# The front of an expert-sorted sequence kernel: fills, first index and small products in another order

## The chip, the cores and the metric

One core of a Trainium2 chip runs the whole program. The metric is the time on the device of one execution, in microseconds (us), as the median of several runs. Engines are called PE (matrix products), DVE (vector), ACT (scalar), POOL (GpSimd) and SP (the engine whose queue issues the weights' DMAs).

## What is computed

The input x has 128 sequences of 32 tokens of 128 features. Each sequence has two angles, an expert of 8, a domain of 16 and a safety score. Four stages follow each other:

```
x: pairs of features are rotated, (0,1) by theta and (2,3) by phi
x: h = gelu(x @ Wi[e] + bi[e]); o = h @ Wo[e] + bo[e]; y = layernorm(o + x) * gamma[e] + beta[e]
x: hid = gelu(x @ down); out = hid @ W[domain] (or hid, if the domain is out of range) + emb; layernorm(up(out) + x)
x: x + strength(sequence) * (x @ basis @ ... @ resp + biases), with basis from Gram-Schmidt of U and V
```

## The kernel before

**Sorting and windows.** The sequences are sorted by expert into W = 38 windows of four slots (Q = 4), each window with one expert, and a window's 128 rows are four sequences of 32 tokens. Ten blocks (NB) of four windows (WB = 4) are gathered from x by POOL's indirect DMAs, each of 256 KB (`gather`, L259). The order of the sequences comes from the front: DVE makes one-hot tables of the experts (`oh1r`, `oh1`, L517 and L519), PE turns them into ranks and starts (L811 to L815), DVE into places (`place_t` L553 for the first KA = 2 blocks, `place` L569 for all), PE into indices (L820), DVE into integers (`gi`, L563), and POOL gathers the rows. The angles take the same way into the table `tr` of each row's sines and cosines (L831 to L837, L373).

**A block's turn.** `turn_a` (ACT, L357) scales the two halves of a gathered block, `turn_b` (DVE, L602) adds the other part of the rotation in four steps, `x_turn` (PE, L850) transposes, `x_T` (ACT, L366) copies out of PSUM.

**A window.** Four products of the first layer (`to_hidden`, L860, products on L869), GELU on ACT (L415), four products of the second with the residual and the bias (`to_tokens`, L874, products on L883), statistics on DVE (L636, L643), variance and its power on POOL (L283, L286), the normalized y on DVE (L655), its transpose on PE two to four windows later (`turn`, L887) and its scaling into batch order on ACT (`to_order`, L397). All f32 products on PE are recorded as two pieces each.

**Weights.** SP loads wi and wo of each window (256 KB each) into rings of four buffers (NWI), wi when the first layer of four windows before is done, wo when its second layer is. It issues in program order. At w = 9 it also waits for `dG`, the 512 KB of domain matrices that POOL gathers (L293), and writes them to DRAM; at w = 13, 17, 21 and 25 it reads parts of them back:

```
                after(sp, "mm2_done", w - NWI + 1)
                ld(sp, wo[:, w % NWI, :], ...)
                if w == 9:
                    sp.wait_ge(s["dG_done"], 16)
                    ld(sp, dw_dram, dG[:, :], "dwd_done")
```

**The elimination loop.** Gram-Schmidt of U and V runs beside the windows as an elimination on Z (64 x 64), one column a window for A = 32 windows: DVE shuffles a row (L640), POOL takes a power (L274) and masks a column (L277), and DVE does four steps (L659 to L667). It starts from the products of U and V with themselves (`gram_mm`, L846).

**Batch order.** The products of `by_order` (L917) give the domain of each batch position (`e2g_i`, from which dG is gathered), the output row numbers and the score. DVE takes them out of PSUM (L622 to L629), PE spreads the row numbers (`rows_out`, L931), DVE makes `row_i` and `saf` (L671, L672).

**Order of work.** Every engine's program is written out by hand in one order, and semaphores are its only ties to the others, so an instruction that waits holds all behind it on its engine. `keep_warm` (L797) and `keep_busy` (L803) are products of zeros that fill waits of PE: 512 columns of f32, and 128 columns of f32.

Of the kernel before, what the change touches and what calls it, by code (L numbers as in the profile page):

```python
# [5 lines left out]
def cond_seq_program(nc, x, expert1_col, expert1_row, expert2_col, angles, l1_w,  # L6
# [5 lines left out]
    B, S, D = x.shape  # L12
# [39 lines left out]
    with ctx:  # L52
# [192 lines left out]
        def _(pool):  # L245
# [25 lines left out]
            for w in range(W + 2):  # L271
# [18 lines left out]
                if w == 3:  # L290
# [48 lines left out]
        def _(act):  # L339
# [17 lines left out]
            def turn_a(k):  # L357
# [4 lines left out]
                act.activation(parts4(xr, k % 2)[:, :, 0:2], parts4(xg, k)[:, :, 0:2], ACT.Copy, scale=tr[:, k, 4:5])  # L362
# [14 lines left out]
            act.activation(vecW[:, 0:IC + 1, :].rearrange("p c w -> p (c w)"), bk[4][:, 0:(IC + 1) * W], ACT.Copy)  # L377
            act.activation(vecW[:, IC + 1, :], bk[4][:, (IC + 1) * W:(IC + 2) * W], ACT.Identity, bias=upb)\
# [14 lines left out]
            act.wait_ge(s["vec_done"], 1)  # L393
# [12 lines left out]
            for w in range(W + 1):  # L406
# [93 lines left out]
        def _(dve):  # L500
            def split3(k, full, rest, parts):
# [10 lines left out]


# [38 lines left out]
            n = KA * WB * Q  # L552
            dve.tensor_scalar(place_t[:, :, :], const("slots")[:, 0:n].rearrange("p (n o) -> p n o", o=1).broadcast_to([B, n, SO]),  # L553
                              at[:, 0:1], at[:, 1:2], ALU.subtract, ALU.is_equal).then_inc(s["place_done"], 1)
# [4 lines left out]
            dve.tensor_tensor(base[:, 2:3], base[:, 1:2], base[:, 0:1], ALU.subtract).then_inc(s["base_done"], 1)  # L559
            dve.wait_ge(s["ang_d"], 2)  # L560
            dve.tensor_scalar(ang[:, 6:8], ang[:, 2:4], float(3.14159265358979 / 2), None, ALU.add).then_inc(s["ang_e"], 1)
            dve.wait_ge(s["gi_mm"], 1)
            dve.tensor_scalar(gi[:, 0:KA], bk[3][:, 0:KA], const("octet"), None, ALU.add).then_inc(s["gi_done"], 1)  # L563
# [5 lines left out]
            dve.tensor_scalar(place[:, :], const("slots"), at[:, 0:1], at[:, 1:2], ALU.subtract, ALU.is_equal)\  # L569
               .then_inc(s["place_done"], 1)  # L570
            dve.wait_ge(s["trig_done"], 1)
            dve.tensor_scalar(ang[:, 6:8], ang[:, 8:10], -1.0, None, ALU.mult).then_inc(s["nst_done"], 1)
# [5 lines left out]
            dve.wait_ge(s["slot_mm"], 1)  # L578
            for tile, rows_, m in ((of_slot, NP, "in_block"), (of_last, NSB - NP, "in_last")):
                v = bk[1][0:rows_, 0:7] if m == "in_block" else bk[1][0:rows_, 7:14]  # L580
                dve.tensor_tensor(tile[0:rows_, :, :], v.rearrange("p (o c) -> p o c", o=1).broadcast_to([rows_, NB, 7]),
                                  const(m, rows_).rearrange("p (k o) -> p k o", o=1).broadcast_to([rows_, NB, 7]), ALU.mult)\
                   .then_inc(s["of_slot_done"], 1)
# [37 lines left out]
            dve.wait_ge(s["sorted_mm"], 1)  # L621
            dve.tensor_copy(e2g_i[:, :], bk[6][:, 200:201]).then_inc(s["e2g_done"], 1)  # L622
# [171 lines left out]
        def _(pe):  # L794
# [55 lines left out]
            def x_turn(k):  # L850
# [3 lines left out]
                if k == 3:  # L854
                    pe.wait_ge(s["bias_done"], 1)
# [325 lines left out]
```

## Time and profile before

| what | value |
|---|---|
| runs of the kernel before | 154.85, 155.05, 156.25 us; median 155.05 |
| the profiled execution, own time | 155.93 us |
| its span | 154.1 us |
| PE busy | 144.1 us, 93% |
| DVE busy | 111.4 us, 72% |
| ACT busy | 100.6 us, 65% |
| POOL busy | 96.7 us, 63% |
| moved by DMA | 27.99 MB, mean 182 GB/s |

The span runs from the first to the last recorded instruction, and the execution's own time is 1.8 us longer. Times in the rows are microseconds from the span's start. A row of a timeline has start, duration, engine, line, operation, output and inputs; in brackets stands how long the engine was idle before it and for what. A row of the chain of waits has start and length of a piece of work, merged where the same work follows itself. A busy PE is not a PE at its peak.

### The profile page before, as it was taken

The page shows a single profiled execution, that of the slowest core. Times are in us where ns is not written, and L with a number is a line of the kernel's source. Part 1 is how long each engine was busy: PE and PEld are TensorE (multiplying, and loading weights), DVE is VectorE, ACT ScalarE, POOL GpSimd, SP SyncE. Part 2 cuts the span into 40 slices and gives each one's busy share as a digit, 9 for nine tenths or more (in the row PEclk, how much of TensorE's full clock was granted, in tenths as well). Part 3 has the DMA queues.
Part 4 walks back from the last instruction along what each step waited for, and adds up shares of the span by engine and source line. Part 5 has one row for each costly group of instructions (what it writes and reads, how often), then busy time and mean ns, then how long its engine had stood idle before and what let it go on. Part 6 is the DMA issues. An engine that isn't in the chain of part 4 may idle for free.

```text
span 154.1 us, 5073 instructions
## 1 busy us (share of the span) xinstructions
PE 144.1 (93%) x1633; PEld 132.2 (86%) x1633; DVE 111.4 (72%) x534; ACT 100.6 (65%) x309; POOL 96.7 (63%) x199
## 2 busy tenths in 40 slices
PE   6999999999999999998999999999998999997770
PEld 3589999999999999998999999998776688886660
DVE  0759367797978978787987989865155777789950
ACT  3044186587687878868687786866558886666610
POOL 4253055878687877878778777333136668878642
PEclk9999999999999999999999999999999999999999
DMA  4628596699989899798988867730000000211223
GB/s 87 243 70 275 182 318 186 224 304 334 355 286 249 296 258 307 243 257 309 250 276 287 264 212 243 257 115 1 4 0 4 4 4 2 77 68 68 102 106 136
DMA packets 18156, 27.99 MB, mean 182 GB/s; under 512 B 6425, under 2 KB 6866, under 8 KB 18130
## 3 DMA queue, kind: packets, MB, share of 16 engines
q1 hardware_dynamic: 16076, 21.90, 44.2%
q0 software_dynamic: 1584, 5.24, 10.6%
q10 hardware_dynamic: 470, 0.53, 1.1%
q8 instruction: 13, 0.21, 0.6%
q14 instruction: 13, 0.11, 0.2%
HBM read 25.02 MB, written 2.65 MB: 179 GB/s over the span
## 4 chain that ended last, share of the span: by engine, by line
PE 78%; DMA 7%; issue 4%; ACT 3%; POOL 2%; DVE 2%; SPq 1%; POOLq 1%; ACTq 0%; DVEq 0%
PE bank L869 20%; PE bank L883 20%; DMA wi<-in_l_w 7%; PE bank L1018 4%; PE bank L857 3%; PE bank L1052 3%; PE bank L806 3%; PE bank L1028 3%; PE bank L800 2%; ACT y L460 2%; PE bank L1009 2%; PE bank L878 2%; PE bank L891 2%; PE bank L842 2%; PE bank L997 1%
## 5 line engine op out<-in xcount | busy, mean ns | idle before, releaser
L415 ACT ACTIVATE hT<-bank,vecW 128x128 f32<-128x128 f32 x152 | 43.4, 374 | 3.8 <-PE bank L869 3.7
L869 PE MATMUL bank<-xT,wi 128*128 128x128 f32 x304 | 42.5, 285 | 0.6 <-DMA wi<-in_l_w 0.5
L883 PE MATMUL bank<-wo,hT 128*128 128x128 f32 x304 | 42.7, 284 | 0.0
L869 PEld LDWEIGHTS bank<-xT,wi 128*128 128x128 f32 x304 | 38.7, 199 | 1.0 <-DMA wi<-in_l_w 1.0
L883 PEld LDWEIGHTS bank<-wo,hT 128*128 128x128 f32 x304 | 37.5, 195 | 0.5
L274 POOL TENSOR_TENSOR gsv<-Zp,phalf 64x1 f32<-64x1 f32 x32 | 22.8, 714 | 18.4 <-DVE Zp L640 18.3
L402 ACT ACTIVATE x1T<-bank,vecW 128x128 f32 x38 | 17.5, 461 | 18.3 <-PE bank L891 18.2
L286 POOL TENSOR_TENSOR rstd<-ve,mhalf 128x1 f32<-128x1 f32 x38 | 21.0, 552 | 3.2
L606 DVE SCALAR_TENSOR_TENSOR xr<-xg,tr,xr 128x128 f32<-128x128 f32 x40 | 16.6, 427 | 0.7 <-ACT xr L363 0.6
L655 DVE TENSOR_SCALAR y<-bank,mv,rstd 128x128 f32<-128x128 f32 x38 | 15.1, 398 | 0.6 <-POOL rstd L286 0.6
L262 POOL DMA_INDIRECT xg<-in_x,gi x10 | 10.5, 1048 | 7.8 <-DVE gi L563 4.3
L309 POOL TENSOR_TENSOR ln2s<-ln2s,mhalf 128x4 f32<-128x4 f32 x8 | 8.2, 1024 | 10.5 <-DVE ln2s L749 10.5
L737 DVE BATCH_NORM_STATS2 bst<-bank 128x6 f32<-128x128 f32 x32 | 7.1, 286 | 9.6 <-PE bank L1018 9.6
L636 DVE BATCH_NORM_STATS2 bst<-bank 128x6 f32<-128x128 f32 x38 | 10.9, 286 | 3.3 <-PE bank L883 3.3
L460 ACT ACTIVATE y<-bank,ln2s 128x128 f32<-128x128 f32 x32 | 12.0, 458 | 1.0 <-POOL ln2s L312 1.0
L283 POOL TENSOR_SCALAR ve<-mv 128x1 f32<-128x1 f32 x38 | 7.3, 192 | 7.2 <-DVE mv L643 7.2
L659 DVE TENSOR_SCALAR gsv<-gsv 64x1 f32<-64x1 f32 x32 | 4.7, 145 | 9.2 <-POOL gsv L274 6.2
L322 POOL DMA_INDIRECT out<-x2k,row_i x8 | 8.4, 1048 | 4.2 <-DVE x2k L730 3.5
L891 PE MATMUL bank<-cst,y 128*128 128x128 f32 x38 | 10.8, 283 | 0.0
L878 PE MATMUL bank<-cst,xT 128*128 128x128 f32 x38 | 10.5, 277 | 0.0
L667 DVE SCALAR_TENSOR_TENSOR Z<-Zp,gsv,Z 64x64 f32<-64x64 f32 x32 | 8.9, 277 | 1.1
L664 DVE TENSOR_SCALAR gsv<-gsv 64x1 f32<-64x1 f32 x32 | 8.5, 265 | 1.2
(214 smaller groups left out, 272.2 us busy)
## 6 DMA issues: line engine op xcount, KB each, us to landing
wi<-in_l_w SPq DMA_DIRECT2D x38, 256.0 KB, 3.6
wo<-in_l_w SPq DMA_DIRECT2D x38, 256.0 KB, 3.5
prm<-in_params SPq DMA_DIRECT2D x1, 852.5 KB, 5.4
dw_by_batch<-dG SPq DMA_DIRECT2D x1, 512.0 KB, 5.0
dW<-dw_by_batch SPq DMA_DIRECT2D x4, 128.0 KB, 4.4
cst<-in_const_f ACTq DMA_DIRECT2D x1, 193.5 KB, 5.5
cst<-in_const_f ACTq DMA_DIRECT2D x1, 182.0 KB, 2.6
xg<-in_x,gi POOLq DMA_INDIRECT x10, 4.3
```

The lines of the kernel that those rows point to most:

```text
L274: pool.tensor_tensor(gsv[:, 0:1], Zp[:, w:w + 1], phalf[0:2 * A, :], ALU.pow)\
L286: pool.tensor_tensor(rstd[:, p:p + 1], ve[:, p:p + 1], mhalf[:, 0:1], ALU.pow)\
L402: act.activation(x1T[:, :, bass.ds(at_w, Q * SO)], T1[:, 0:NP].rearrange("p (g k) -> p g k", g=G), ACT.Identity, scale=vecW[:, IC, w:w + 1 ...
L415: act.activation(hT[:, w % 2, c * NP:(c + 1) * NP], half(w, c), ACT.Gelu, bias=vecW[:, c, w:w + 1]).then_inc(s["gelu_done"], 1)
L460: last = act.activation(y2[:, p, g * D:(g + 1) * D], UP[p][:, g * D:(g + 1) * D], ACT.Identity, scale=ln2s[:, r, 1, g:g + 1], bias=ln2s[:, ...
L606: dve.scalar_tensor_tensor(parts4(xr, k % 2)[:, :, o], parts4(xg, k)[:, :, i_], tr[:, k, c:c + 1], parts4(xr, k % 2)[:, :, o], ALU.mult, A ...
L636: dve.bn_stats(bst[:, v % 2, :], OT[v % 3][:, 0:NP]).then_inc(s["bst_done"], 1)
L655: dve.tensor_scalar(y1[:, u % NY, :], OT[u % 3][:, 0:NP], mv[:, u % 2, 0:1], rstd[:, u % 2:u % 2 + 1], ALU.subtract, ALU.mult).then_inc(s[ ...
L869: last = mm(half(w, c), wi[:, w % NWI, c * D:(c + 1) * D], xT[:, w, :], start=True, stop=True)
L878: mm(OT[w % 3][:, 0:NP], xT[:, w, :], ident, is_transpose=True, start=True, stop=False)
L883: last = mm(OT[w % 3][:, 0:NP], hT[:, w % 2, c * NP:(c + 1) * NP], wo[:, w % NWI, c * D:(c + 1) * D], start=False, stop=(c == IC - 1))
L891: pe.transpose(T1[:, 0:NP], y1[:, w % NY, :], ident).then_inc(s["y1T_done"], 1)
```

## The change

- POOL fills `brow3`, `in_group` and `rb3` before it waits for the constants and copies `row`.
- `place_t` is made in two halves, each with its own product and its own integer index, so the first gather waits for the first alone. `place` stands ahead of them on DVE. The window tables (`ohw`) and SP's table come behind the indices, and the slots' products and `of_slot` stand ahead of those of the windows.
- PE runs one `keep_warm` and not two; three places of `keep_busy` are gone, and one stands now between `x_turn(0)` and the first window. `keep_busy` has 512 columns of bf16.
- DVE's turn of a block starts after ACT's first half.
- The products of U and V, and those for gamma and beta (`affine`), stand behind the first layer of window 0, with their copies on ACT behind the turn of block 1.
- `by_order` stands behind window 3's step on PE, its five operations on DVE at w = 4; `rows_out` at w = 5 and its two operations at w = 6. Their PSUM is now bank 7, which the blocks' transposes use as well, so `x_turn(2)` waits for them.
- POOL gathers dG at w = 5 and not at w = 3. SP's program is the same.

On POOL, at w = 3, there stood in the kernel before (gsv is the elimination loop, ve and rstd are a window's statistics, the last row is w = 4):

```order
L274 TENSOR_TENSOR gsv<-Zp,phalf 64x1
L277 TENSOR_TENSOR gsv<-Z,cst 64x1
L283 TENSOR_SCALAR ve<-mv 128x1
L286 TENSOR_TENSOR rstd<-ve,mhalf 128x1
L293 DMA dG<-in_dom_w,e2g_i 128x1024
L274 TENSOR_TENSOR gsv<-Zp,phalf 64x1
```

and now, at w = 5:

```order
L274 TENSOR_TENSOR gsv<-Zp,phalf 64x1
L277 TENSOR_TENSOR gsv<-Z,cst 64x1
L283 TENSOR_SCALAR ve<-mv 128x1
L286 TENSOR_TENSOR rstd<-ve,mhalf 128x1
L262 DMA xg<-in_x,gi 128x512
L293 DMA dG<-in_dom_w,e2g_i 128x1024
L274 TENSOR_TENSOR gsv<-Zp,phalf 64x1
```

The gather of dG moved two windows back and stands directly behind a block's gather. On SP, at w = 9 and 10, in both kernels (ISA rows are register steps; the wait for dG stands ahead of dG's write):

```order
L174 ISA
L174 DMA wo<-in_l_w 128x512
L174 DMA dw_by_batch<-dG 128x1024
L174 ISA
L174 DMA wi<-in_l_w 128x512
```

Nothing moved there: the loads of window 10 stay behind dG's write. On PE, from the vector products to the second window's first layer, in the kernel before (L842 the vectors, L846 U and V, L806 fillers, L857 the transposes of block 0, L924 to L928 by batch order, L869 the first layer):

```order
L842 MATMUL bank<-ohw,prm 128x38 x6
L846 MATMUL bank<-prm 32x32 x2
L806 MATMUL bank<-zeros 128x128 x2
L857 MATMUL bank<-cst,xr 128x128 x4
L924 MATMUL bank<-by_id,order_t 128x1
L925 MATMUL bank<-by_id,order 128x2
L926 MATMUL bank<-order,by_id 18x128
L928 MATMUL bank<-prm 32x1 x4
L869 MATMUL bank<-xT,wi 128x128 x4
L934 MATMUL bank<-of_pos,cst 128x16
L869 MATMUL bank<-xT,wi 128x128 x4
```

and now (L850 the vectors, L819 fillers, L884 the transposes, L896 the first layer, L862 U and V):

```order
L850 MATMUL bank<-ohw,prm 128x38 x4
L819 MATMUL bank<-brow 128x512 x2
L884 MATMUL bank<-cst,xr 128x128 x4
L819 MATMUL bank<-brow 128x512 x2
L896 MATMUL bank<-xT,wi 128x128 x4
L862 MATMUL bank<-prm 32x32 x2
L850 MATMUL bank<-ohw,prm 128x38 x2
L896 MATMUL bank<-xT,wi 128x128 x4
```

The products of U and V, two of the six vector products and the batch-order products left the stretch ahead of the first layer.

The diff, cut to what the list speaks of:

```diff
@@ POOL
-            pool.wait_ge(s["ld_const"], 16)
-            pool.tensor_copy(ang[:, 12:13], const("row")).then_inc(s["row_done"], 1)
             pool.memset(brow3[:, :, :], 0.0)
             pool.memset(in_group[:, :, :, :], 0.0)
             pool.memset(rb3[:, :], 0.0).then_inc(s["pad_zero"], 1)
+            pool.wait_ge(s["ld_const"], 16)
+            pool.tensor_copy(ang[:, 12:13], const("row")).then_inc(s["row_done"], 1)
...
-                pool.wait_ge(s["gi_done"], 1 if k < KA else 2)
+                pool.wait_ge(s["gi_done"], min(k, KA) + 1)
...
-                if w == 3:
+                if w == 5:
                     pool.wait_ge(s["e2g_done"], 1)
                     pool.indirect_dma_start(dG[:, :], None, dom_w,
@@ ACT
-                act.activation(parts4(xr, k % 2)[:, :, 0:2], parts4(xg, k)[:, :, 0:2], ACT.Copy, scale=tr[:, k, 4:5])
+                act.activation(parts4(xr, k % 2)[:, :, 0:2], parts4(xg, k)[:, :, 0:2], ACT.Copy, scale=tr[:, k, 4:5])\
+                   .then_inc(s["rot_a"], 1)
...
                 if w == 0:
                     turn_a(1)
+                    act.wait_ge(s["vec_mm"], 2)
+                    act.activation(vecW[:, IC, :], bk[5][:, 128:128 + W], ACT.Copy)
+                    act.activation(vecW[:, IC + 1, :], bk[5][:, 128 + W:128 + 2 * W], ACT.Identity, bias=upb)\
+                       .then_inc(s["vec_done"], 1)
@@ DVE
-                dve.wait_ge(s["rot_a"], k + 1)
+                dve.wait_ge(s["rot_a"], 2 * k + r // 2 + 1)
...
+                if w == 4:
+                    dve.wait_ge(s["sorted_mm"], 1)
+                    dve.tensor_copy(e2g_i[:, :], bk[7][:, 200:201]).then_inc(s["e2g_done"], 1)
...
+                if w == 6:
+                    dve.wait_ge(s["pos_mm"], 1)
+                    dve.tensor_scalar(row_i[:, :], bk[7][:, 400:400 + 2 * NQ:2], const("octet"), None, ALU.add)
+                    dve.tensor_copy(saf[:, 2, :], bk[7][:, 401:400 + 2 * NQ:2]).then_inc(s["sorted_done"], 1)
@@ PE
-                    mm(bk[0][:, 0:NP], zeros[:, 0:NP], zeros[:, 0:NP], start=True, stop=True)
+                    mm(bk[0][:, :], brow3[:, 0, :], brow3[:, 0:4, :].rearrange("p i n -> p (i n)"), start=True, stop=True)
...
-            keep_warm(2)
+            keep_warm(1)
...
+                if k == 2:
+                    pe.wait_ge(s["sorted_done"], 1)
...
             x_turn(0)
-            by_order()
+            keep_busy(2)
...
                 if w == 0:
-                    rows_out()
+                    gram()
+                    affine()
+                if w == 2:
+                    pe.wait_ge(s["vec_done"], 2)
...
+                if w == 3:
+                    by_order()
+                if w == 5:
+                    rows_out()
```

## Rows read from the trace of the kernel before

**Rows 1.** The page, granted clock of PE in 40 slices, in tenths of full.
```profile
PEclk9999999999999999999999999999999999999999
```

**Rows 2.** Chain of waits, 0 to 50 us: start, length, what.
```profile
6.68 1.15 PE bank L806 x4
...
12.20 2.71 PE bank L842 x12
...
17.16 0.22 PE bank L924 x2
...
18.41 2.01 PE bank L869 x8
...
24.30 0.89 PE bank L869 x8
...
37.19 5.29 DMA wi<-in_l_w
```

**Rows 3.** Timeline of all engines, 0 to 22 us.
```profile
3.55 0.94 POOL L255 MEMSET brow<- 128x1024 bf16 x1
...
3.77 1.08 DVE L517 TENSOR_SCALAR oh1r<-e1r_i,cst 24x128 f32<-24x128 int32 x1
...
9.04 1.14 POOL L262 DMA_INDIRECT xg<-in_x,gi  x1 [4.26 <-DVE gi L563]
...
12.53 0.53 ACT L362 ACTIVATE xr<-xg,tr 128x256 f32<-128x256 f32 x1
...
13.50 1.51 DVE L606 SCALAR_TENSOR_TENSOR xr<-xg,tr,xr 128x128 f32<-128x128 f32 x4
...
17.20 0.60 ACT L369 ACTIVATE xT<-bank 128x512 f32<-128x512 f32 x1 [1.75 <-PE bank L857]
...
18.50 0.16 DVE L622 CAST e2g_i<-bank 128x1 int32<-128x1 f32 x1 [2.39 <-PE bank L928]
...
19.08 0.21 DVE L640 STREAM_SHUFFLE Zp<-Z 64x64 f32<-64x64 f32 x1
...
21.94 0.48 DVE L606 SCALAR_TENSOR_TENSOR xr<-xg,tr,xr 128x128 f32<-128x128 f32 x1 [0.57 <-ACT xr L363]
```

**Rows 4.** Timeline of SP's queue, 18 to 60 us.
```profile
35.71 0.33 SPq L174 DMA_DIRECT2D wo<-in_l_w  x1
36.08 0.43 SPq L174 DMA_DIRECT2D dw_by_batch<-dG  x1
37.19 0.34 SPq L174 DMA_DIRECT2D wi<-in_l_w  x1
```

**Rows 5.** Waits of PE, 0 to 100 us: total, times, longest.
```profile
PE bank L869 <- DMA wi<-in_l_w: 0.5, 1, 0.5
```

**Rows 6.** Timeline of POOL, 18 to 60 us.
```profile
29.17 1.03 POOL L293 DMA_INDIRECT dG<-in_dom_w,e2g_i  x1 [0.16 <-issue]
...
34.11 1.03 POOL L262 DMA_INDIRECT xg<-in_x,gi  x1 [0.17 <-issue]
```

**Rows 7.** Timeline of DVE, 18 to 46 us, shuffles of windows 4, 5 and 6.
```profile
29.18 0.21 DVE L640 STREAM_SHUFFLE Zp<-Z 64x64 f32<-64x64 f32 x1
...
31.94 0.21 DVE L640 STREAM_SHUFFLE Zp<-Z 64x64 f32<-64x64 f32 x1
...
34.12 0.21 DVE L640 STREAM_SHUFFLE Zp<-Z 64x64 f32<-64x64 f32 x1
```

**Rows 8.** Tile dG, 0 to 42 us, its gather at 29.17.
```profile
DMA to landing us min/median/max: 6.3/6.3/6.3
```

**Rows 9.** Tile wi, 0 to 42 us.
```profile
DMA to landing us min/median/max: 2.6/3.4/5.3
```

**Rows 10.** Tile xg, 9 to 9.5 us, the first gather alone.
```profile
DMA to landing us min/median/max: 3.4/3.4/3.4
```

**Rows 11.** Timeline of all engines, 88 to 92 us, y of window 26.
```profile
88.49 0.40 DVE L655 TENSOR_SCALAR y<-bank,mv,rstd 128x128 f32<-128x128 f32 x1
88.94 0.14 PEld L891 LDWEIGHTS bank<-cst,y 128*128 128x128 f32 x1
```

More of the change, by code:

```diff
@@ L376, in _ @@
             act.wait_ge(s["ld_prm"], 16)
[L377 to L378 removed]
+            act.activation(vecW[:, 0:IC, :].rearrange("p c w -> p (c w)"), bk[4][:, 0:IC * W], ACT.Copy)\
                .then_inc(s["vec_done"], 1)
@@ L550, in _ @@
             dve.wait_ge(s["at_done"], 1)
-            n = KA * WB * Q
-            dve.tensor_scalar(place_t[:, :, :], const("slots")[:, 0:n].rearrange("p (n o) -> p n o", o=1).broadcast_to([B, n, SO]),
-                              at[:, 0:1], at[:, 1:2], ALU.subtract, ALU.is_equal).then_inc(s["place_done"], 1)
+            for k in range(KA):
+                n = slice(k * WB * Q, (k + 1) * WB * Q)
+                dve.tensor_scalar(place_t[:, n, :],
+                                  const("slots")[:, n].rearrange("p (n o) -> p n o", o=1).broadcast_to([B, WB * Q, SO]),
+                                  at[:, 0:1], at[:, 1:2], ALU.subtract, ALU.is_equal).then_inc(s["place_done"], 1)
             dve.wait_ge(s["ang_d"], 1)
@@ L815, in _ @@
             mm(bk[6][:, 0:2], oh1r[0:E1, :], base[0:E1, 0:2], start=True, stop=True).then_inc(s["at_mm"], 1)
[L816 to L818 removed]
             for k in range(KA):
[L820 to L823 removed]
+                pe.wait_ge(s["place_done"], k + 1)
+                mm((bk[3], bk[7])[k][:, 0:1], place_t[:, k * WB * Q:(k + 1) * WB * Q, :].rearrange("p n o -> p (n o)"),
+                   const("row"), start=True, stop=True).then_inc(s["gi_mm"], 1)
+            pe.wait_ge(s["row_done"], 1)
+            pe.wait_ge(s["place_done"], KA + 1)
+            pe.wait_ge(s["nst_done"], 1)
+            mm(bk[1][:, 0:7], place[:, 0:NP], ang[:, 6:13], start=True, stop=True)
+            mm(bk[1][0:NSB - NP, 7:14], place[:, NP:NSB], ang[:, 6:13], start=True, stop=True).then_inc(s["slot_mm"], 1)
             pe.wait_ge(s["ohw_done"], 1)
@@ L838, in _, with vectors, gram, affine @@
                 .then_inc(s["tr_mm"], 1)
+            def vectors(c, at_):
+                rows_c = bi_s[:, c * D:(c + 1) * D] if c < IC else (g_s, be_s)[c - IC]
+                return mm(at_, rows_c, ohw[0:E1, 0, 0:W], start=True, stop=True)
             pe.wait_ge(s["ld_prm"], 16)
-            for c in range(IC + 2):
-                rows_c = bi_s[:, c * D:(c + 1) * D] if c < IC else (g_s, be_s)[c - IC]
-                last = mm(bk[4][:, c * W:(c + 1) * W], rows_c, ohw[0:E1, 0, 0:W], start=True, stop=True)
+            for c in range(IC):
+                last = vectors(c, bk[4][:, c * W:(c + 1) * W])
             last.then_inc(s["vec_mm"], 1)
-            pe.wait_ge(s["gi_done"], 1)
-            for m in range(2):
-                last = mm(bk[3][A * m:A * m + A, 0:A], uv_s[:, m * A:(m + 1) * A], uv_s[:, m * A:(m + 1) * A], start=True, stop=True)
-            last.then_inc(s["gram_mm"], 1)
             keep_busy(2)
+            def gram():
+                pe.wait_ge(s["gi_done"], 1)
+                for m in range(2):
+                    last = mm(bk[3][A * m:A * m + A, 0:A], uv_s[:, m * A:(m + 1) * A], uv_s[:, m * A:(m + 1) * A],
+                              start=True, stop=True)
+                last.then_inc(s["gram_mm"], 1)
+            def affine():
+                pe.wait_ge(s["ew_done"], 2)
+                for c in (IC, IC + 1):
+                    last = vectors(c, bk[5][:, 128 + (c - IC) * W:128 + (c - IC + 1) * W])
+                last.then_inc(s["vec_mm"], 1)
             def x_turn(k):
```

74 lines of the change are left out of this document (31 added, 43 removed).

## The prediction

> **What bounds the kernel now.** I read the page first: PE shows work in 93% of the span (the table above), so what has to be asked is which of its work and waits in the first 45 us can go, and who takes over. The granted clock is full in every slice [rows 1], yet the chain of waits [rows 2] gives eight pieces of the first layer 2.01 us at 18.41 and 0.89 us at 24.30. The first is what 1.2 GHz gives and the second what 2.4 GHz gives. PE had been busy since 1.3 us when it changed, so the window blocks start on the slow clock today.
>
> Then I read the timeline of the front [rows 3]: the path to the first block is ids, ranks, first index, gather (issued at 9.04), turn on ACT (12.53) and DVE (13.50 to 15.01), transposes, copy out (17.20, 0.60), first layer. PE holds everything up on top: six vector products (2.71 us) and fillers stand ahead of the transposes, and the products by batch order from 17.16 on stand ahead of the first layer at 18.41 [rows 2].
>
> Last, by engine: behind the front two other chains run almost as slow as PE. One is the weights. SP waits in order, and window 10's weights are its fourth act in a tight place: the load of wo for window 9 at 35.71, then the wait for dG, the write of dG at 36.08, then wi at 37.19 [rows 4], which lands 5.29 us later, at 42.48, with PE waiting [rows 2, 5]. At best such a load takes 2.6 us [rows 9], so the DMA engines are loaded there. dG was gathered by POOL at 29.17 [rows 6] and landed after 6.3 us [rows 8], at 35.5: 0.2 us ahead of the SP's need. There is no slack on that wait. The other is the elimination loop (DVE shuffle, POOL power, four DVE steps): 2.18 us a window, 2.76 where POOL issued a gather ahead of its power [rows 7]. PE needs about 2.2. Late in the loop PE's transpose waits for it: y is written from 88.49 to 88.89 and PE loads it at 88.94 [rows 11].
>
> **The front, part by part.** Zero fills: DVE's one-hot operation takes 1.08 us while POOL's fill of brow runs from 3.55 to 4.49 [rows 3]. With the fills ahead of the constants POOL is idle then. Such an operation on 24 partitions takes some 0.3 us, so 0.75 us goes (bounds 0 and 1.08 less 0.2, 0.9).
>
> First index alone: the filler of four pieces ahead of its product, 1.15 us [rows 2], goes, the comparison that makes it is halved, and one product of two remains. Part of the filler lay under DVE's comparison. I take 0.4 us (bounds 0 and 1.15). The first gather then starts at 9.04 - 0.75 - 0.4 = 7.9 and lands after 3.4 us [rows 10] at 11.3. The transform table is earlier still, since a filler and the window products no longer stand ahead of it, so ACT turns at 11.35 and not 12.53.
>
> Half a turn at a time: DVE starts after ACT's first half (0.53) and no longer after both: 11.9, and with 1.51 us ends at 13.4, against 15.01. Transposes as before, some 1.15 from loading to the last, 14.6; copy 0.6, 15.2. The two wide fillers behind the transposes are bf16 and 512 columns; no row has that. Four f32 pieces of 128 columns take 1.15 us, so one takes 0.29; I take 0.45 each, 0.9 in all (bounds 0.3 and 1.8), which ends at 15.5, hardly behind the copy. The two ahead of the transposes lie in the wait for DVE. Four vector products are 2.71 x 4/6 = 1.8 us and end ahead of them. So the first layer starts at about 15.4, against 18.41: 3.0 us earlier (2.0 to 3.5).
>
> What comes back into PE's row: the gram products, at most 0.3; two vector products, 2.71 x 2/6 = 0.9; the products by batch order, 18.41 - 17.16 = 1.25 on the slow clock, more with their loading, and some 0.8 on the fast one. The row products only move. That is 1.9 us, and leaves 1.1. The clock: if it rises as long after the blocks' start as today, nothing changes; each first-layer group that it makes fast saves 1.12 us. I count 0.1, for 1.2 in all, and keep 0 and 1.5. The third transpose block now waits for the sorted rows on DVE. DVE is late there (below), for about 0.6 us, but this is covered by what follows. PE would be ready for window 10 at 42.48 - 0.5 (its wait today, [rows 5]) - 1.2 = 40.8.
>
> **What the change does to POOL and SP.** The gather of dG moves from window 3 to window 5 in POOL's order, and there it stands behind the gather for block 4. SP's order is the same: write of dG between window 9 and window 10. When does POOL get there? The loop cannot start until gram is done: 15.4 + 2.0 + 0.3, and Z's two copies 0.35, so its first shuffle is at 18.05, against 19.08 [rows 3]. From there to window 4's shuffle it took 10.1 us, 29.18 - 19.08. Now DVE's wait of 0.57 us for ACT's turn of block 1 goes, and the five sorting operations, 19.08 - 18.50 = 0.6, come in at window 4 [rows 3]; the two row copies leave window 0, which gives a little more. That is 10.0, so 28.0. Window 5 follows 2.18 later, as dG's issue is gone from window 3: 30.2. From window 5's shuffle (31.94) to the gather at 34.11 is 2.17, and one such issue takes 1.03 [rows 6, 7]. So the gather for block 4 is at 32.4, and dG at 33.4: 4.2 us later than today, with everything else 1.2 us earlier.
>
> Queued behind POOL's two gathers is window 6's power, so the loop loses another 0.5 us there. Queued behind SP's wait for dG are its write and then every load of weights from window 10 on, and PE waits for those.
>
> dG's landing: 6.3 us is the one row for it; the first xg gather, half the bytes on quiet engines, took 3.4. SP has issued all that it may by 34.5, so the engines empty. I take 5.3: 38.7. From dG's write to wi of window 10 is 37.19 - 36.08 = 1.1 us: 39.9. wi took 5.29 there, and 2.6 at best [rows 2, 9]. It has dG's write ahead of it but little else, and I take 3.6: 43.5. PE is ready at 40.8 and waits 2.7 us. Against 42.48 today that is +1.0. Behind it nothing of the program changed, and the weights that follow are issued every 0.55 us. PE's late waits for the loop shrink, since the loop is now ahead of PE: -0.2.
>
> The Trainium skill, "DMA: Bandwidth & Descriptors", section on issuing engines, says that DMAs issued by scalar, sync and gpsimd all run on the same 16 engines and interleave. By it a dG gather issued 1 us behind another gather shares with it and with SP's last loads; that is an argument for the 6.3 and not the 5.3, and would make the sum +2.0 and not +1.0. The trace agrees: dG took 6.3 us among SP's loads, and the first gather 3.4 on quiet engines [rows 8, 10].
>
> **The sum.** +1.0 - 0.2 = +0.8 us. The profiled execution took 155.93 us for a span of 154.1, so it would be 156.7; the median of the runs is 155.05, 0.9 below the profiled one, and with the same +0.8 that is 155.9 us. Ends of the unknown costs: dG issued at 32.8 and landing after 4.4 (the quiet gather's 3.4 and 1.0 for the other half of the bytes), wi after 2.6, gives 41.0, hardly a wait of PE at all, and -1.7 with the last term; dG issued at 33.8, landing after 6.3, and wi after 5.3 gives 46.6, which is +3.9.
>
> **Rivals.** First, the front's gain survives: dG or wi comes back fast enough that PE never waits at window 10. Then PE's 1.2 and the 0.5 of today's wait count, -1.7 us, 153.35, or as far as -2.5 with an early clock. For it: the engines are idle while SP waits. Against it: PE is ready 7.4 us after dG's issue, 1.2 of it goes between the two, and 6.2 remain for dG and wi together, and the rows have 6.3 and 5.29.
>
> Second, slower: the wait is the full one. Both transfers take what they take today, 33.4 + 6.3 + 0.1 + 1.1 + 5.3 = 46.2, +3.7 less 0.2: 158.55. From 9.6 us for the two together, against my 8.9, the kernel is slower by over 1%. For it: these are the only rows for these two transfers. Against it: in them the engines were full with loads that SP, waiting, can't issue now. The rule of the Trainium skill above speaks for this rival.
>
> Third, the elimination loop binds: dG comes in time, but PE's lead of 1.2 us runs up against y. The loop is ahead by 1.2 us at window 4, less 0.5 for the double gather and 0.3 for the row operations at window 6, plus 0.6 for dG's old place: 1.0 at best, against PE's 1.7. PE's late waits [rows 11] then come back and take the difference. Time 155.05 - 1.0 = 154.05; it decides once PE is more than 1.0 us ahead of today. Against it: a wait at window 10 lets the loop catch up, as above.
>
> **Chances.** Forecast (a wait at window 10 that eats the gain and a bit more): 0.52. Slower by the full wait: 0.25. Gain survives: 0.10. Loop binds: 0.13. A measurement of this kernel can tell about 1% from no change. Below 153.5 lies the first rival's better half and a bit of the third: 0.08. Above 156.6 lie the slower rival and a quarter of the forecast's own spread, 0.12: 0.37. Within 1%: 0.55. The range leaves out about a tenth on each side: 153.8 to 158.3.
>
> **What would show it.** After the change: DVE's one-hot operation at 0.3 us; the first gather near 7.9; the first layer at 15.4; dG's issue at 33.4 directly behind an xg gather; SP with nothing issued between about 34.5 and 38.7; a wait of PE for wi of some 2.7 us, ending near 43.5, and the longest of the trace. If dG's issue is right and PE's wait is under 1 us, my transfer times are wrong. If the first layer isn't before 16.5, the front is. If the wait is there and the end is still earlier than before, then the work behind window 10 was not bound by PE, and the whole reading fails.

## The result and the profile after

The changed kernel takes 159.15 us (median of 5 runs, 157.23 to 160.01), the kernel before, run beside it, 155.85 (5 runs, 154.85 to 157.09). The ratio is 1.0188, 95% interval 1.0124 to 1.0252: slower by 1.9%, with 1.2 to 2.5 inside the interval. Forecast were 155.9 us and a range of 153.8 to 158.3. All ratios here leave out runs over 1.5% above the same kernel's fastest, in this case two of the changed kernel's five, so that the ratio can be smaller than the distance of the medians.

The profiled execution is the quickest of the five: 157.23 us for a span of 155.4, 1.3 us over the profiled one of before. So the profile shows 1.3 us of the loss, and the runs show 2 us more that this execution does not have. Both have to be found.

The front did what was forecast. Timeline of all engines of the changed kernel, 3 to 22 us (columns: start, length, engine, line, operation, tiles, count, idle before and what ended it), against [rows 3]:

```profile
3.78 0.27 DVE L530 TENSOR_SCALAR oh1r<-e1r_i,cst 24x128 f32<-24x128 int32 x1
...
7.70 1.15 POOL L262 DMA_INDIRECT xg<-in_x,gi  x1 [4.11 <-DVE gi L579]
...
11.47 0.52 ACT L362 ACTIVATE xr<-xg,tr 128x256 f32<-128x256 f32 x1 [1.16 <-DMA xg<-in_x,gi]
...
15.48 2.05 PE L896 MATMUL bank<-xT,wi 128*128 128x128 f32 x8
...
18.14 0.21 DVE L657 STREAM_SHUFFLE Zp<-Z 64x64 f32<-64x64 f32 x1
...
20.25 1.51 DVE L618 SCALAR_TENSOR_TENSOR xr<-xg,tr,xr 128x128 f32<-128x128 f32 x4
20.41 1.78 POOL L274 TENSOR_TENSOR gsv<-Zp,phalf 64x1 f32<-64x1 f32 x1 [1.15 <-DVE Zp L657]
```

One-hot 0.27 us, first gather at 7.70, first layer at 15.48 against 18.41 [rows 2]: 2.9 us earlier. The last two rows hold what the forecast did not have: POOL's power for window 1 takes 1.78 us beside DVE's turn. In the kernel before, the same power began ahead of the turn and took 0.56 (timeline of all engines, 20 to 24 us):

```profile
21.45 0.56 POOL L274 TENSOR_TENSOR gsv<-Zp,phalf 64x1 f32<-64x1 f32 x1 [1.25 <-DVE Zp L640]
...
21.94 1.55 DVE L606 SCALAR_TENSOR_TENSOR xr<-xg,tr,xr 128x128 f32<-128x128 f32 x4 [0.57 <-ACT xr L363]
```

Then POOL, timeline of the same kernel, 32 to 36 us, against [rows 6], and SP's queue, 33 to 44 us, against [rows 4]:

```profile
32.66 1.03 POOL L262 DMA_INDIRECT xg<-in_x,gi  x1 [0.17 <-issue]
33.99 0.94 POOL L293 DMA_INDIRECT dG<-in_dom_w,e2g_i  x1 [0.30 <-issue]
34.95 0.60 POOL L274 TENSOR_TENSOR gsv<-Zp,phalf 64x1 f32<-64x1 f32 x1
```

```profile
35.04 0.33 SPq L174 DMA_DIRECT2D wo<-in_l_w  x1
39.84 0.33 SPq L174 DMA_DIRECT2D dw_by_batch<-dG  x1
40.85 0.34 SPq L174 DMA_DIRECT2D wi<-in_l_w  x1
41.38 0.33 SPq L174 DMA_DIRECT2D wo<-in_l_w  x1
```

dG is issued 4.8 us later than before, right behind a gather. It lands after 5.8 us, the larger of the two DMAs in this row (the changed kernel's tile dG, 0 to 45 us; the other is the write): 33.99 + 5.8 = 39.8, where SP goes on:

```profile
DMA to landing us min/median/max: 3.3/4.6/5.8
```

SP issues nothing for 4.8 us, then the write and window 10's wi, 3.66 us later than before. PE, timeline 39 to 47 us, and PE's waits, 5 to 100 us (total, times, longest), against [rows 5]:

```profile
39.48 1.06 PE L896 MATMUL bank<-xT,wi 128*128 128x128 f32 x8
...
40.64 1.11 PE L910 MATMUL bank<-wo,hT 128*128 128x128 f32 x8
44.32 1.16 PE L896 MATMUL bank<-xT,wi 128*128 128x128 f32 x8 [2.57 <-DMA wi<-in_l_w]
...
46.98 1.06 PE L896 MATMUL bank<-xT,wi 128*128 128x128 f32 x8
```

```profile
PE bank L896 <- DMA wi<-in_l_w: 2.8, 2, 2.6
PE bank L884 <- DVE xr L618: 0.7, 1, 0.7
```

The start of each window's first layer, read off the two timelines, says where the time goes:

| first layer of window | before | after | after - before |
|---|---|---|---|
| 0 | 18.34 | 15.48 | -2.86 |
| 3 | 26.57 | 24.79 | -1.78 |
| 4 | 28.58 | 27.59 | -0.99 |
| 9 | 40.14 | 39.48 | -0.66 |
| 10 | 42.52 | 44.32 | +1.80 |
| 31 | 90.66 | 91.95 | +1.29 |
| 37 | 103.78 | 105.07 | +1.29 |

The products moved behind window 0's first layer (U and V, two of the vector products) take 1.1 us back before window 1, the products by batch order 0.8 at window 4, small things 0.3 up to window 9, and the wait of 2.6 us turns a lead of 0.66 into a lag of 1.80. Behind it 0.5 us comes back by window 31.

### The profile page after: what moved, and what is told of

Its sections match the earlier page's. It is cut to its first block, busy times and chain, and to the rows that moved or that the text cites. A ratio compares the mean times of both kernels' runs of the same rounds, so it can differ in the third digit from the quotient of the medians.

```text
span 155.4 us, 5055 instructions
## 1 busy us (share of the span) xinstructions
PE 140.8 (91%) x1621; PEld 127.9 (82%) x1621; DVE 111.2 (72%) x536; ACT 100.7 (65%) x310; POOL 97.7 (63%) x199
## 4 chain that ended last, share of the span: by engine, by line
PE 59%; DMA 13%; DVE 8%; POOL 6%; issue 5%; ACT 4%; SPq 1%; POOLq 1%; ACTq 0%; DVEq 0%
PE bank L896 16%; PE bank L910 16%; DMA wi<-in_l_w 6%; PE bank L1052 4%; DMA dG<-in_dom_w,e2g_i 4%; POOL gsv L274 4%; PE bank L1086 3%; PE bank L884 3%; PE bank L1062 3%; ACT y L463 2%; DMA xg<-in_x,gi 2%; PE bank L1043 2%; PE bank L918 2%; PE bank L905 2%; DMA e1r_i<-in_expert_row 2%
## 5 line engine op out<-in xcount | busy, mean ns | idle before, releaser
L896 PE MATMUL bank<-xT,wi 128*128 128x128 f32 x304 | 42.7, 286 | 2.8 <-DMA wi<-in_l_w 2.8
L896 PEld LDWEIGHTS bank<-xT,wi 128*128 128x128 f32 x304 | 38.6, 199 | 4.1 <-DMA wi<-in_l_w 3.2
L274 POOL TENSOR_TENSOR gsv<-Zp,phalf 64x1 f32<-64x1 f32 x32 | 24.2, 755 | 20.0 <-DVE Zp L657 19.8
```

What stands on the lines that cost most here:

```text
L274: pool.tensor_tensor(gsv[:, 0:1], Zp[:, w:w + 1], phalf[0:2 * A, :], ALU.pow)\
L896: last = mm(half(w, c), wi[:, w % NWI, c * D:(c + 1) * D], xT[:, w, :], start=True, stop=True)
```

## The experiments

In short, A: SP's ordered wait for dG, through wi of window 10, is the whole loss, and the front's gain is eaten there. B: part of the loss is PE's clock. C: without the wait the elimination loop holds the end, so that the front's gain never arrives. e1 to e4, e5 to e8 and e9 to e12 each share one set of runs of the kernel before, with medians of 155.77, 155.84 and 155.57.

**e1, the changed kernel again.** No edit.

> The changed kernel as it is, for its own spread. Theory 1 (PE's wait of some 2.6 us for window 10's weights, and in some executions PE's clock falls in that wait and the work behind it runs slowly until it has risen again): executions lie near 157.2 us where the granted clock is 0.995 or more, and near 159 to 160 where it is 0.98, so time and clock go together. Theory 2 (the work moved into the windows costs the time; the clock is a matter of the shortened front with its fewer fillers): the same spread here, it is told apart by the other three.

Measured: 159.15 (158.21 to 162.79, 6 runs), before 155.77; ratio 1.0224 [1.0159, 1.0288]. Here the profile fell on the longest execution, 162.79, and shows what the first one hides. The page's row of the granted clock, against [rows 1], and the windows of this kernel from 38 to 58 us (busy time of PE, PEld, DVE, ACT and POOL with counts, then granted clock, DMA share, GB/s):

```profile
PEclk9999999999965999999999999999999999999996
```

```profile
38.00:42.00 4.00, 4.00 (x41) 3.83 (x41) 3.56 (x19) 2.42 (x9) 2.92 (x8) 1.00 0.55 185
42.00:46.00 4.00, 1.22 (x11) 1.02 (x9) 3.53 (x19) 2.30 (x7) 3.05 (x7) 0.94 0.78 263
46.00:50.00 4.00, 3.44 (x16) 3.38 (x17) 0.84 (x4) 1.03 (x4) 1.34 (x4) 0.50 0.87 282
50.00:54.00 4.00, 4.00 (x28) 3.99 (x28) 1.88 (x10) 1.70 (x6) 1.52 (x4) 0.71 0.52 173
54.00:58.00 4.00, 4.00 (x39) 3.98 (x38) 3.45 (x19) 2.84 (x11) 2.74 (x8) 1.00 0.94 251
```

PE waits from 43 to 46.5, and its clock goes to the lower level, 1.2 GHz (0.50), in the wait. It rises again between 50 and 54 us. Missing clock: 0.06 x 4 + 0.50 x 4 + 0.29 x 4 = 3.4 us, which is 6.8 us at half speed. PE's timeline of the same kernel:

```profile
40.94 1.06 PE L896 MATMUL bank<-xT,wi 128*128 128x128 f32 x8
...
46.56 2.08 PE L896 MATMUL bank<-xT,wi 128*128 128x128 f32 x8 [3.34 <-DMA wi<-in_l_w]
...
51.63 1.39 PE L896 MATMUL bank<-xT,wi 128*128 128x128 f32 x8
```

Window 10's round takes 5.07 us here, 2.66 in the first profile: 2.4 us, as much again as the wait. And window 9 starts at 40.94, behind the kernel before (40.14) and not 0.66 ahead: the clock rose at 25.0 us here, at 21.9 in the first profile and at 23.8 before (these times are the trace's record of the clock, and the lengths of the products agree with them).

How common is the fall? The mean granted clock is listed for every run: of the eleven runs in both sets the changed kernel has eight at 0.970 to 0.984, with 158.9 to 162.8 us, and three at 0.996 to 0.999, with 157.23, 158.21 and 159.15. So the expectation, 157.2 us with a high clock and 159 to 160 with 0.98, came in part: the lower means go with the longer times, but 159.15, the median, lists 0.996. The mean alone doesn't say where the clock was low either. A mean of 0.984 over 157 us is 2.5 us of missing clock, less than the 3.4 of this profile's fall alone, and six of e6's twelve runs list 0.982 to 0.985, although PE waits only 1.0 us for wi in e6's profile and the clock does not fall there. So B holds beside A in this profile, at 2.4 us and more; that it does in most runs is not shown.

**e2, dG gathered at window 3 again**, all else of the change kept.

```diff
-                if w == 5:
+                if w == 3:
```

> The changed kernel with dG's gather back at window 3 on POOL, all else kept. Theory 1: dG is issued near 28.5 and lands by 35, SP's write stands near 35.2, PE's wait at window 10 is under 0.6 us, no execution has a granted clock of 0.98, and the time is 154.3 to 155.3 us, below the kernel before. Theory 2: nothing changes, 157 to 160 us.

Measured: 155.45 (154.34 to 156.85, 10 runs), ratio 0.9965 [0.992, 1.001], all clocks at 0.990 or over; 154.3 to 155.3 was expected. One number in POOL's order takes the whole loss back, and the gain of the front is still not there. PE's waits, 5 to 100 us:

```profile
PE bank L884 <- DVE saf L653: 1.3, 1, 1.3
PE bank L884 <- DVE xr L618: 0.8, 2, 0.5
PE bank L831 <- DVE place_t L567: 0.6, 1, 0.6
PE bank L896 <- DMA wi<-in_l_w: 0.3, 1, 0.3
```

The first is the new wait of the third transpose block for the sorted rows. It ends at 33.6 us, long before window 10, so it was not hidden by the wait there. It goes with an early rise of the clock: 1.3 and 1.1 us in e2 and e5, where the clock rose at 18.0 and 17.9 us and PE came early; 0.3 and 0.2 in e12 and e7 (22.6 and 23.2); none in the changed kernel's two profiles. Window 9 starts at 39.96 and window 37 at 103.36, only 0.2 and 0.4 ahead of before, although the first layer of window 0 is 2.8 ahead. The loop's shuffle of window 4 is at 28.35, 0.8 ahead [rows 7].

**e3, the kernel before with nothing but dG's gather moved** to window 5.

```diff
-                if w == 3:
+                if w == 5:
```

> The kernel before with one edit, dG's gather at window 5 on POOL. Theory 1: dG issued near 35.2, landing near 41, window 10's weights issued near 42.1 and landed near 45.6, so PE waits some 3.5 us more than before; 158.5 to 162 us, with clocks of 0.98 in some executions. Theory 2: as before, 155.2 to 156.5 us.

Measured: 160.79 (158.97 to 162.07, 4 runs), ratio 1.025 [1.0159, 1.034], from two of the four: this edit alone costs the kernel before at least as much as the whole change does. PE's timeline:

```profile
47.20 2.08 PE L869 MATMUL bank<-xT,wi 128*128 128x128 f32 x8 [4.58 <-DMA wi<-in_l_w]
...
51.88 1.06 PE L869 MATMUL bank<-xT,wi 128*128 128x128 f32 x8
```

The clock falls here too (0.50 in the stretch from 46 to 50 us), 4.68 us for the round. All four runs list 0.931 to 0.969, but the kernel before has means near 0.95 without any such wait, so this list proves no fall in the other three. dG is issued at 35.05 here, 1.1 us later than in the changed kernel, and lands after 7.7 us and not 5.8, so the wait is 4.6 and not 2.6:

```profile
DMA to landing us min/median/max: 3.3/5.5/7.7
```

**e4 and e11, PE kept at work in its wait**: six and eight products of zeros ahead of window 10's first layer. They add work and change no result.

```diff
+                if w == 10:
+                    for _ in range(6):        # 8 in e11
+                        mm(bk[2][:, 256:512], zeros[:, 0:NP], zeros[:, 0:256], start=True, stop=True)
```

> The changed kernel with six products of zeros (f32, 256 columns, some 0.43 us each) on PE ahead of window 10's first layer, to fill 2.6 us of the wait. Theory 1: the fillers cost nothing or at most 0.3 us, the clock does not fall, every execution is at 157.0 to 157.8 us with a granted clock of 0.99 or more. Theory 2, or a clock that falls for another cause: the slow executions of 159 to 160 us stay.

> The changed kernel with eight zero products of 256 columns (3.7 us) ahead of window 10's first layer, so that PE has work for the whole of its wait for wi. The products cost time of their own where the weights land first: window 10's first layer then starts at about 46.0, against 44.32 in the changed kernel's profile and 46.56 in its run e1. Theory (the runs of 159 and more are those in which the clock falls in the wait): clock at .99 or over in every run, a narrow spread within 1 us, median 158.5; the profile shows no fall of the clock behind 42 us. Rival (the fall is not what makes the runs long, or comes from elsewhere): the same spread of 157.2 to 162 as before, and 1.7 us more in the median, 160.8.

Measured: e4 158.81 (156.57 to 160.19, 4 runs), too spread to decide, and far from the 157.0 to 157.8 expected of every run. Its profiled run, 158.40 with a mean clock of 0.998, is of use all the same. Its products end at 45.05, and PE still waits, 3.4 us behind the issue of wi at 42.11 (PE's timeline, 40 to 46 us):

```profile
42.29 2.76 PE L981 MATMUL bank<-zeros 128*128 128x256 f32 x12
45.52 0.71 PE L896 MATMUL bank<-xT,wi 128*128 128x128 f32 x4 [0.48 <-DMA wi<-in_l_w]
```

So in this execution the weights alone put window 10 at 45.52, 1.2 us later than in the first profile, with no fall of the clock. e11 158.43 (157.23 to 159.23, 6 runs), ratio 1.0189 [1.014, 1.0238]. PE's timeline of e11:

```profile
42.23 3.62 PE L981 MATMUL bank<-zeros 128*128 128x256 f32 x16
45.69 1.05 PE L896 MATMUL bank<-xT,wi 128*128 128x128 f32 x8
46.58 0.27 PE L918 MATMUL bank<-cst,y 128*128 128x128 f32 x1
```

Window 10 starts 1.4 us later than in the changed kernel's first profile: 0.9 because wi is issued at 41.76 and not 40.85, and 0.5 because the products outlast the load. Still the median is 0.7 lower than the changed kernel's. Five of the six clocks are at 0.992 or over, where the changed kernel had three of eleven, and no run is above 159.23, where it had four. That is in line with a fall of the clock in the wait as the cause of the longest runs, and with so few runs it is no more. The size, some 1.2 us in the median (the 0.7 and the 0.5), is an estimate, and the intervals of the two ratios overlap. The expectation of 0.99 in every run and a band of 1 us missed: one run lists 0.984 all the same, and the spread is 2.0 us (5.6 without the products).

**e5, SP's wait and write two windows later**, dG's gather left at window 5.

```diff
-                if w == 9:
+                if w == 11:
...
-                if w in (13, 17, 21, 25):
-                    h = (w - 13) // 4
+                if w in (15, 19, 23, 27):
+                    h = (w - 15) // 4
```

> The changed kernel with dG's gather left at window 5; only SP's wait for dG and its write stand two windows later (w = 11, the reads back at 15, 19, 23 and 27). Theory 1 (SP's ordered wait is the channel, not the gather itself): window 10's weights are issued near 35.6 and PE's wait there is under 0.6 us; dG has landed near 40 when SP gets to its write near 39.5; 154.5 to 156 us. Rival (the late gather itself, or its bandwidth beside the weights, or the work moved into the windows costs): 157 us or more.

Measured: 155.95 (154.58 to 156.94, 12 runs), ratio 1.0012 [0.9978, 1.0045]. SP's queue in this kernel:

```profile
35.76 0.34 SPq L174 DMA_DIRECT2D wi<-in_l_w  x1
36.86 0.33 SPq L174 DMA_DIRECT2D wo<-in_l_w  x1
37.44 0.33 SPq L174 DMA_DIRECT2D wi<-in_l_w  x1
39.53 0.33 SPq L174 DMA_DIRECT2D wo<-in_l_w  x1
39.92 0.42 SPq L174 DMA_DIRECT2D dw_by_batch<-dG  x1
```

dG is as late as in the changed kernel, its write goes out at the same 39.9, but four loads have passed ahead of it, and PE has no wait for wi between 5 and 100 us. So A's channel is SP's order, not the gather: 3.2 us by moving a wait in a queue. Window 10 starts at 41.32, 1.2 ahead of before, and window 37 at 103.35, 0.4 ahead: behind 55 us PE pauses some 0.25 us for y once in four windows, four times in all. That is C.

**e6, the sorting one window earlier** on top of e2, to take the wait of 1.3 us away.

```diff
-                if w == 3:
+                if w == 2:
...
-                if w == 5:
+                if w == 4:
```

> The version of e2 (dG at window 3) with the products by batch order one window earlier on PE and DVE, and the row products and their copies one window earlier too. If the 1.3 us that PE waited in e2 for the sorted rows ahead of the third transpose block costs time: that wait is gone and the time falls by 0.3 to 1.0 us against e2's 155.45. If the elimination loop is what binds behind the front, PE's lead is taken back later and the time stays within 0.3 us of e2.

Measured: 156.7 (154.5 to 160.3, 12 runs), ratio 1.0001 [0.996, 1.0043]. The wait for sorted rows is gone from the profile and window 37 starts at 103.21 (103.36 in e2). Nothing is gained. That the loop takes it back fits, but this profile is no clean test: its clock rose at 21.8 us, and with a late rise the wait is short in e12 and e7 too, without this edit.

**e7, the fills behind the constants again** on top of e2.

```diff
+            pool.wait_ge(s["ld_const"], 16)
+            pool.tensor_copy(ang[:, 12:13], const("row")).then_inc(s["row_done"], 1)
...
-            pool.wait_ge(s["ld_const"], 16)
-            pool.tensor_copy(ang[:, 12:13], const("row")).then_inc(s["row_done"], 1)
```

> The version of e2 with POOL's fills put back behind the wait for the constants. Theory: DVE's one-hot operation takes 1.0 us again and not 0.27, the first gather is issued near 8.4 and not 7.7, the first layer starts 0.75 us later, and the time is 0 to 0.75 us longer than e2's, the less the more the loop and not PE's front binds.

Measured: 156.26 (155.6 to 158.95, 12 runs), ratio 1.0026 [0.9995, 1.0057]. The one-hot operation takes 1.18 us (0.27 in e2), the first gather is at 8.39 (8.01) and the first layer at 15.95 (15.55). But the expert ids came 0.5 us earlier in this profile: the one-hot operation starts at 3.58, in e2 at 4.09. From there to the first gather it is 4.81 us against 3.92, so the fills' place is worth 0.9 us in the front, where 0.75 was forecast. Window 37 is 0.7 later than in e2, whose clock rose 5 us earlier; what of the 0.7 is the fills' is not shown.

**e8 and e9, the loop's start earlier.** If C is right, what helps is an earlier first shuffle. e8 is e6 with the products U·V ahead of the first transposes; e9 is e8 with the SP order of e5.

```diff
+            gram()
+            keep_busy(2)
...
-                    gram()
```

> The version of e6 with the products of U and V ahead of the first transposes, as before the change, so that the elimination loop can start. If the loop binds: first shuffle near 14.8 and not 18.2, window 2's shuffle 0.3 to 0.9 us earlier, time 0.3 to 0.9 us below e6, and about 1% below the kernel before (154 to 154.6 us). If it does not bind: the same time as e6, or up to 0.3 us longer, since the products come back into the front.

> Everything of the changed kernel that helped, put together: the products U·V ahead of the first transposes, dG gathered at window 3, the sorting one window earlier, and SP's wait and write moved to window 11. What it tells apart: whether after e8 the end is still held by SP's wait (then this is faster) or by the elimination loop. Theory (the loop holds PE's late windows once no weight is late; the write two windows later only frees SP): within 0.5 us of e8 in the end, 155.4 median, no wait of PE for wi at window 10, first layer of window 37 near 103.2, and e8's median with 1 us less for the runs in which the clock falls. Rival (the weights are what PE's last windows wait for): first layer of window 37 under 102.7 and a median under 154.6.

Measured: e8 155.94 (153.45 to 157.99, 7 runs), of which three are at 153.5 and four at 155.9 and over; its ratio, 0.9845 [0.9791, 0.9899], goes by the three, and its median is no lower than the 155.84 of the kernel before. Expected were 154 to 154.6. e9 153.51 (153.16 to 156.23, 6 runs, five of them under 153.8), ratio 0.9871 [0.9832, 0.9909], before 155.57: faster than the kernel before by 1.3%, and 5.6 us under the changed one's 159.15. Its timeline, all engines, 14 to 21 us:

```profile
14.88 0.21 DVE L657 STREAM_SHUFFLE Zp<-Z 64x64 f32<-64x64 f32 x1
...
15.71 2.02 PE L898 MATMUL bank<-xT,wi 128*128 128x128 f32 x8
...
18.22 1.16 PE L898 MATMUL bank<-xT,wi 128*128 128x128 f32 x8
```

The first shuffle is 4.2 us ahead of before [rows 3], and the second window's first layer is already quick, 1.16 us where the changed kernel took 2.08. Window 4's shuffle is at 26.74, 2.4 ahead [rows 7], window 37 at 101.51, 2.3 ahead. Expected for e9 was e8's end, and that missed: the rival's numbers came (under 102.7, under 154.6). But e8's three best runs have the same 153.5, and its profile fell on a run whose clock rose at 22.7 us, against 17.6 in e9's. So the order of SP is not shown to have made the difference between the two; how often the clock rises early may have.

e8's profile also shows where C stops. Its first shuffle is 4.3 us ahead of before and the end is not: window 37 starts at 103.72, before at 103.78. DVE's timeline, 20 to 24 us, has the reason:

```profile
22.83 0.30 DVE L639 BATCH_NORM_STATS2 bst<-bank 128x6 f32<-128x128 f32 x1 [1.69 <-PE bank L912]
...
23.05 0.22 DVE L657 STREAM_SHUFFLE Zp<-Z 64x64 f32<-64x64 f32 x1
```

In DVE's order the statistics of window 0 stand ahead of the loop's third shuffle, and they wait for PE's second layer, which runs at the lower clock here. So the third shuffle, expected 0.3 to 0.9 us ahead of e6's 23.10, is at 23.05. In e9 the clock was up by then, and the third shuffle is at 21.39:

| profile | clock rises | first shuffle | third shuffle | last shuffle | first layer of window 37 |
|---|---|---|---|---|---|
| before | 23.8 | 19.08 | 24.56 | 92.28 | 103.78 |
| e2 | 18.0 | 18.21 | 23.40 | 91.45 | 103.36 |
| e5 | 17.9 | 17.93 | 23.13 | 91.86 | 103.35 |
| e6 | 21.8 | 17.93 | 23.10 | 91.74 | 103.21 |
| e12 | 22.6 | 18.04 | 23.21 | 91.52 | 103.02 |
| e8 | 22.7 | 14.79 | 23.05 | 92.24 | 103.72 |
| e9 | 17.6 | 14.88 | 21.39 | 90.02 | 101.51 |

With a late start of the loop (e2, e5, e6, e12) an early and a late rise give nearly the same end, as C says. An earlier start is seen to help only where PE's first windows are quick as well, in two profiles that differ in SP's order too. That SP's order is not needed for it is what e8's own three runs at 153.5 say, 1 us under e6's quickest. From the third shuffle to the last it is 67.7 us before and 68.0 to 69.2 in the others, so part of every lead goes on the way. The operations by batch order, which now stand in the loop's order on DVE, are there; no run takes out their share.

**e10, the kernel before with SP's later write, and e12, e2 and e5 together.** Edits as in e5 and e2.

> The kernel before, with SP's wait and write of dG two windows later and nothing else. It tells what the kernel before pays for SP's order with dG gathered early. Theory (0.5 us wait at window 10, hidden later by the elimination loop): 155.6, at most 0.3 faster; the wait for wi at window 10 is gone and PE's waits for the loop grow by as much. Rival (the weights bind the kernel before): 155.3 or less, and window 37's first layer 0.5 us earlier than 103.78.

> The changed kernel with both repairs at once: dG gathered at window 3 as in the kernel before, and SP's wait and write at window 11. If each repair only takes the same wait away, together they give no more than one: 155.5 to 156 (theory: the loop holds the end, the gain of the front is gone all the same, and the first layer of window 37 starts at 103.3). Rival: the two waits are different ones and add up, 154.6 or less with window 37 at 102.5.

Measured: e10 155.69 (154.85 to 156.34, 12 runs), ratio 1.0019 [0.9988, 1.005], window 37 at 104.00: the 0.5 us wait of the kernel before cost nothing, as the theory said. e12 155.15 (154.43 to 155.87, 12 runs), ratio 0.9979 [0.9951, 1.0007], window 37 at 103.02: a little better than expected and not the sum of two gains. The two repairs take the same wait away.

## Why the prediction was right and wrong

Its way through the kernel held in the profile of the quickest execution. First gather 7.9 forecast, 7.70 found; first layer 15.4, 15.48; first shuffle 18.05, 18.14; shuffles of windows 4 and 5 28.0 and 30.2, 28.33 and 30.50; gather for block 4 32.4, 32.66; dG 33.4, 33.99; dG's landing after 5.3, 5.8; SP's step from write to wi 1.1, 1.01; from wi's issue to PE's start 3.6, 3.5. PE's wait is 2.7 against 2.57 by luck: PE was ready at 41.75 and not 40.8, and the weights were as late. e2, e3 and e5 show that this chain, and not something that runs beside it, makes the loss: the late gather alone makes the kernel before 2.5% slower, and the order of SP alone gives it all back.

The error of 3.25 us has three parts. The profiled execution was to take 156.7 and took 157.23: 0.5. That is the start of window 10, 43.5 forecast and 44.32 found, made of dG's issue 0.6 late and its landing 0.5 long, less what is regained behind it. The base was a median of three, 155.05, carried as "0.9 below the profiled one"; in five runs it is 155.85: 0.8. The rest, 1.9, is between the changed kernel's quickest run, which was profiled, and its median. Four profiles have this front and this order, and the changed kernel's first is the earliest of them at every point from window 9 on (e4 and e11 differ by the products ahead of window 10 alone):

| profile | clock rises | window 9 | dG issued | lands after | window 10 | own time |
|---|---|---|---|---|---|---|
| changed, first | 21.9 | 39.48 | 33.99 | 5.8 | 44.32 | 157.23 |
| e4 | 22.9 | 40.17 | 34.69 | 6.4 | 45.52 | 158.40 |
| e11 | 23.3 | 40.12 | 34.63 | 6.1 | 45.69 | 159.16 |
| e1 | 25.0 | 40.94 | 35.45 | 6.6 | 46.56 | 162.79 |

The clock of the front moves dG too: DVE takes the products by batch order out of PSUM at w = 4, behind PE's window 3 and ahead of the loop's shuffle. In e1 that shuffle is at 29.80 and not 28.33, and dG follows it. So 1.2 of the 1.9 can come without any fall of the clock, as in e4. The other 0.7 is not taken apart; falls of the clock are part of it.

**The step that failed is the price of the wait.** "2.7 us. Against 42.48 today that is +1.0" takes one length for the wait, and counts the work behind it as if it ran as before; the step on the clock counts only how it rises in the front, and 0.1 us for it. Two things were found in its place. The wait ends later: window 10 starts at 44.3 to 46.6 us in the four profiles and not at 43.5, since PE's lead over the kernel before, 1.2 us forecast at window 10, is 0.66, 0.0, 0.0 and -0.8 us at window 9, and dG is issued 0.6 to 2.1 us later than forecast and lands after 5.8 to 6.6. And PE's clock can fall to the lower level in that wait: window 10's round then takes 5.07 us and not 2.66 (e1), 2.4 us on top, no term of the sum and in none of the rivals. How many runs pay it is not shown. The two rows for the first layer [rows 2] showed both levels; what they did not say is that a gap puts the slow one back.

So the forecast came near no change, with 0.37 for slower, by a lead and a landing that were too good and a term that was missing. The second rival (158.55) is near the time, by a road that is right in half: it had dG at 6.3 us, and it took 5.8 to 6.6; it had wi at 5.3, and it took 3.4 in all four.

The third rival, the loop, is right for the kernel without the wait. It gave 154.05, 0.8 too low by its base as well; e2, e5 and e12 give 155.45, 155.95 and 155.15. Each has window 37 only 0.4 to 0.8 us ahead of before, since the loop's lead at window 4 is 0.6 to 1.1 and PE can't have more. So even without dG's move this front would have brought nothing that can be measured. The third transpose block's wait for the sorted rows, 0.6 us in the prediction and covered by what follows, is in neither profile of the changed kernel; it is 1.3 us in e2, with an early clock, and nothing was gained in the end by the edit against it (e6). The fills were put at 0.75 us and are worth 0.9 (e7).

No step had POOL's power of window 1 beside DVE's turn. The turn starts at 20.25 and ends at 21.76, the power starts at 20.41 and ends at 22.19, 0.4 us behind it. In the kernel before the power began first. The Trainium skill, "SBUF — State Buffer", section "Who interferes with whom", says that GpSimd and a VectorE operation can lock each other out of one pair of ports for a whole instruction; this row, beside a two-input operation of DVE, agrees with it, and here the wait lasted over all four operations of the turn. It is 1.2 us longer than in the kernel before, but it costs the loop less: the statistics of window 0, which stand ahead of the next shuffle, start at 23.10 and could not have started before PE's second layer ended, at 22.51. That leaves 0.6 us at most. In e8 the power takes 0.56 us, and the third shuffle is only 0.27 us earlier than in the changed kernel, 23.05 against 23.32.

Open: what decides whether the clock rises at 17.6 or 25 us in the front. e2, e5 and e9 had it at 17.6 to 18.0 in their profiles, all others at 21.8 to 25.0, and each kernel has one or two profiles only.

## What to carry to other kernels

Before a gather is moved later, follow the wait on it into the queue where it stands and count what is queued behind it: here one load of weights behind one ordered wait outweighed a whole front's edits. Price a new wait of PE at its length and at the slow round that may follow (e1, e3), and don't take either from one profile: the quickest of eleven executions was profiled first here, and it hid most of the loss. If a second chain at nearly the same rate holds the end, shorten the start of that chain (e9, 1.3%), not of the one that looks busiest, and look for what ties it to the other: in e8's profile the same start was given back to one wait for PE.

## What the runs showed of the hardware

PE's clock fell in waits of 3.3 us (e1) and 4.6 us (e3) and not in the 2.6 us of the changed kernel's first profile. In e1 the clock then stood at the lower level for 6.8 us. The Trainium skill, "TensorE: Matmul & The Clock Gate", section "HAM oscillation — how this bites in real kernels", describes the same thing, a wait for a DMA behind which PE works slowly again; the 0.50 in the stretch from 46 to 50 us agrees.

The page's clock row is at 9 in all slices for nearly all of these kernels, also where the first layer runs 2.05 us instead of 1.06: for the front it is the length of the products that shows the level, and the time at which it changes moves between runs of one kernel. In the experiments, 33 of the 65 runs of the kernel before have a mean clock of 0.944 to 0.953, and they are the shorter ones: median 155.2 us (154.7 to 158.2) against 156.2 (155.6 to 158.4) for those at 0.982 and over. No kernel with the changed front has such runs, and no profile shows one, so why they are short is not explained here; it is one more reason not to read speed off the mean clock.
